# The bias of the second expert layer added by TensorE, through one-hot weights, instead of by VectorE

## The chip, the cores and the metric

One core of one Trainium2 chip. The time is the device time of one launch in microseconds (us). The kernel before took 2806.39 us, the median of three runs.

## What is computed

Two transformer layers over 4096 tokens of 256 channels: linear attention, a mixture of experts, a second attention, a second mixture of experts. The change lies in the last one. Each token goes to 2 of 8 experts of width 684, each with a bias on its two input products:

```python
def _moe_forward(x, centroid, Wg, bg, W1, b1, W2, b2):
    xs = x.reshape(T, D)                       # T = 4096, D = 256
    ...                                        # distances to 8 centroids, top 2, softmax weights we
    for e in range(E):                         # E = 8, H = 684
        h = jax.nn.silu(xs @ Wg[e] + bg[e]) * (xs @ W1[e] + b1[e])
        out = out + we[:, e:e + 1] * (h @ W2[e] + b2[e])
    return out.reshape(x.shape)
```

## The kernel before

The program is a row of stages. Each stage is a block in which the five engines run their own instruction lists, tied by semaphores, and ends with a barrier of all engines. The stages that matter here, in order: `attention` for the second half of the tokens, `attention_out` (names `ao_...`), `route` (`rt_...`), `experts1` (`ex_...`) and `combine` (`cb_...`). An earlier stage of the first layer, `experts0`, has the same shape as `experts1`, without biases. In the first layer its tiles have the same names `ex_...`, so line numbers tell the two apart: L1047 to L1118 are `experts0`, L1935 to L2051 are `experts1`.

`attention_out` projects the attention output (transposes L1775, products L1786), computes norms on ScalarE and VectorE, and adds the residual rows `ao_x` (L1835). Its SyncE queue issues two loads of `ao_x` (L1758), then the loads of the weights of four experts into `wide_wgu` and `wide_w2b` (L1889 to L1892), and then the last two loads of `ao_x`, of which the first waits for the first addition on L1835.

`experts1` works on 71 tiles of 128 rows, each tile of one expert. For one tile:

- POOL gathers 128 rows of 256 numbers by an indirect DMA (L1001) into one of four buffers `ex_xg`.
- TensorE (PE) turns them (L1951, two instructions), ScalarE copies them to `ex_xT` (L1998).
- PE multiplies with the two input matrices of the expert (L1962). The 684 columns of each are cut in three groups `n` of 228. Group `n` gives 456 columns, gate and value side by side, in PSUM bank `n` of `ex_psH`. Each group is two `matmul` calls, and each f32 call is two instructions, so there are 12 instructions for a tile.
- VectorE (DVE) adds the bias (L2032, 128x456), result in `ex_bias`; ScalarE takes the SiLU of the gate half (L2006); DVE multiplies both halves to `ex_h` (L2037).
- PE turns `ex_h` (L1973, 6 instructions), ScalarE and DVE copy it out (L2012, L2044), PE multiplies with the output matrix (L1985, 12 instructions), DVE weighs the result (L2051), and POOL scatters it (L1007).

PE's list is software pipelined by three tiles: in one step it turns tile t, does L1962 of tile t-1, L1973 of tile t-2 and L1985 of tile t-3. PE may overwrite bank `n` of `ex_psH` once DVE's addition has read it (semaphore `added`). The bias of the tile's expert comes from SyncE: for each tile it reads the expert number and broadcasts the rows of `bg` and `b1` over 128 partitions by two DMAs (L1935, 342 KB each), into two buffers. The DVE addition writes its result over the bias in the same buffer.

Of the kernel before, what the change touches and what calls it, by code (L numbers as in the profile page):

```python
# [23 lines left out]
P = 128  # L24
# [1867 lines left out]
        sp.dma_start(k.w2b[HP:HP + 1, e, HK - 1, :], a["L1_ffn_b2"][e:e + 1, :]).then_inc(k.w_in[e], 16)  # L1892


def experts1(nc, k, a):


    G2 = 2 * HW
    with Stage(nc, "ex1") as s:
# [1 line left out]
        xg = s.sb("xg", [P, GR, C])  # L1901
        xT = s.sb("xT", [P, 2, KC, P])
        sg = s.sb("sg", [P, HG, HW])
        BR = 2
        bias = s.sb("bias", [P, BR, HG, 2, HW])
        h = s.sb("h", [P, 2, HG, HW])
        hT = s.sb("hT", [P, 2, HK, P])
        y = s.sb("y", [P, 2, C])
# [3 lines left out]
        psY = s.ps("psY", [P, BANK])  # L1912
        HB = HK // 2
        (x_turned, x_out, h_ready, gated, h_done, h_turned, hl_out, hr_out, y_ready,
         y_done, start, added) = (
            s.sem(v) for v in ("xturned", "xout", "hready", "gated", "hdone", "hturned", "hlout", "hrout", "yready",
                               "ydone", "start", "added"))
        bias_in = s.sems("biasin", BR)
        got, put = s.sems("got", GR), s.sems("put", 2)
        indexed, passed = s.sem("indexed"), s.sem("passed")  # L1920
        with nc.Block() as block:

            @block.gpsimd
            def _(pool):
                slot_transfers(pool, k, idx, odx, xg, y, got, put, x_turned, y_done, indexed, passed)

            @block.sync
            def _(sp):
                for st in steps(sp, NTILE, 4, 0):
                    t, r = st.tile(0), st.slot(0, BR)  # L1930
                    e = sp.value_load(k.tile_expert[0:1, ds(t, 1)], min_val=0, max_val=E - 1)

                    st.again(sp, h_done, (t - BR + 1) * HG)
                    for n, w in enumerate(("L1_ffn_bg", "L1_ffn_b1")):
                        sp.dma_start(bias[:, r, :, n, :], a[w][ds(e, 1), :].rearrange(  # L1935
                            "a (g c) -> (a g) c", g=HG).partition_broadcast(P)).then_inc(bias_in[r], 16)

            @block.tensor
            def _(pe):
                for e in range(E):  # L1940

                    pe.wait_ge(k.w_in[e], 16 * 4)
                pe.wait_ge(start, 2)
                for st in steps(pe, NTILE, 4, 3):
                    if st.on(0):
                        t, g, j = st.tile(0), st.slot(0, GR), st.slot(0, 2)
                        pe.wait_ge(got[g], st.lap(0, GR) * 16 + 16)

                        st.again(pe, x_out, t - 1)
                        for kk in range(KC):  # L1950
                            mm = pe.transpose(psX[:, j, kk * P:(kk + 1) * P], xg[:, g, kk * P:(kk + 1) * P],  # L1951
                                              k.ident[:, :])
                        mm.then_inc(x_turned, 1)
                    if st.on(1):
                        t, j = st.tile(1), st.slot(1, 2)
                        e = pe.value_load(k.tile_expert[0:1, ds(t, 1)], min_val=0, max_val=E - 1)
                        pe.wait_ge(x_out, t + 1)
                        for n in range(HG):

                            st.again(pe, added, t * HG - HG + n + 1)  # L1960
                            for kk in range(KC):
                                mm = pe.matmul(psH[:, n, 0:G2].rearrange("p (n c) -> p n c", n=2), xT[:, j, kk, :],  # L1962
                                               k.wgu[:, ds(e, 1), kk, :, n * HW:(n + 1) * HW].rearrange(
                                                   "p a n c -> p (a n) c"), start=(kk == 0), stop=(kk == KC - 1))
                            mm.then_inc(h_ready, 1)
                    if st.on(2):
                        t, j = st.tile(2), st.slot(2, 2)
                        pe.wait_ge(h_done, t * HG + HG)
                        for n, out in enumerate((hl_out, hr_out)):
                            st.again(pe, out, t)  # L1970
                            for m in range(HB):
                                g = n * HB + m
                                mm = pe.transpose(psG[0:HP, n, m * P:(m + 1) * P],  # L1973
                                                  h[:, j, g // 2, (g % 2) * HP:(g % 2 + 1) * HP], k.ident[:, :])
                            mm.then_inc(h_turned, 1)
                    if st.on(3):
                        t, j = st.tile(3), st.slot(3, 2)
                        e = pe.value_load(k.tile_expert[0:1, ds(t, 1)], min_val=0, max_val=E - 1)

                        st.again(pe, y_done, t)  # L1980
                        for g in range(HK):
                            if g % HB == 0:
                                pe.wait_ge((hl_out, hr_out)[g // HB], t + 1)
                            rows = HP + (g == HK - 1)
                            mm = pe.matmul(psY[:, 0:C], hT[0:rows, j, g, :],  # L1985
                                           k.w2b[0:rows, ds(e, 1), g, :].rearrange("p a c -> p (a c)"),
                                           start=(g == 0), stop=(g == HK - 1))
                        mm.then_inc(y_ready, 1)

            @block.scalar  # L1990
            def _(act):
                for st in steps(act, NTILE, 8, 2):
                    if st.on(0):
                        t, j = st.tile(0), st.slot(0, 2)
                        act.wait_ge(x_turned, t + 1)

                        st.again(act, h_ready, (t - 1) * HG)
                        act.activation(xT[:, j, :, :], psX[:, j, 0:C].rearrange("p (k c) -> p k c", k=KC),  # L1998
                                       ACT.Copy).then_inc(x_out, 1)
                    if st.on(1):  # L2000
                        t = st.tile(1)
                        for n in range(HG):
                            act.wait_ge(added, t * HG + n + 1)

                            st.again(act, h_done, t * HG - HG + n + 1)
                            act.activation(sg[:, n, :], bias[:, st.slot(1, BR), n, 0, :], ACT.Silu).then_inc(gated, 1)  # L2006
                    if st.on(2):
                        t, j = st.tile(2), st.slot(2, 2)
                        act.wait_ge(h_turned, t * 2 + 2)

                        st.again(act, y_ready, t - 1)
                        act.activation(hT[0:HP, j, HB:HK, :],  # L2012
                                       psG[0:HP, 1, 0:HB * P].rearrange("p (k c) -> p k c", k=HB),
                                       ACT.Copy).then_inc(hr_out, 1)

            @block.vector
            def _(dve):
# [4 lines left out]
                for st in steps(dve, NTILE, 4, 2):  # L2022
                    if st.on(0):
                        t, j = st.tile(0), st.slot(0, 2)

                        st.again(dve, h_turned, t * 2 - 2)
                        dve.wait_ge(bias_in[st.slot(0, BR)], st.lap(0, BR) * 32 + 32)
                        for n in range(HG + 1):
                            if n < HG:
                                dve.wait_ge(h_ready, t * HG + n + 1)  # L2030
                                hb = bias[:, st.slot(0, BR), n, :, :]
                                dve.tensor_tensor(hb, psH[:, n, 0:G2].rearrange("p (n c) -> p n c", n=2), hb,  # L2032
                                                  ALU.add).then_inc(added, 1)
                            if n:
                                m = n - 1
                                dve.wait_ge(gated, t * HG + m + 1)
                                dve.tensor_tensor(h[:, j, m, :], bias[:, st.slot(0, BR), m, 1, :], sg[:, m, :],  # L2037
                                                  ALU.mult).then_inc(h_done, 1)
                    if st.on(1):
                        t, j = st.tile(1), st.slot(1, 2)  # L2040
                        dve.wait_ge(h_turned, t * 2 + 1)
# [13 lines left out]
def program(nc, a, out):  # L2055
    k = Consts()
    top = Stage(nc, "top")
    with top:
# [52 lines left out]
        with Stage(nc, "l1") as l1:  # L2111
# [6 lines left out]
            for b in range(NB):  # L2118
                with Stage(nc, f"l1b{b}") as lb:
# [10 lines left out]
                    else:  # L2130
                        stacks.close()
                        wide.__enter__()
                        k.wgu = wide.sb("wgu", [P, E, KC, 2, F1], side="right")
                        k.w2b = wide.sb("w2b", [P, E, HK, C], side="right")
                        k.x = wide.sb("x", [P, NT, C], side="right")
                        k.w_in, k.x_in = wide.sems("win", E), wide.sem("xin")

                        def loads(sp):

# [2 lines left out]

                        attention_out(nc, k, b, k.x[:, TB:NT, :], None, loads)
        route(nc, k, "rt1", 1, k.cent, k.x, lambda sp: load_experts(sp, k, a, range(E // 2, E)))
        experts1(nc, k, a)
        combine(nc, k, "cb1", out.rearrange("b (p t) c -> p b t c", p=P))
        wide.close()

# [41 lines left out]
```

## Time and profile before

| | before |
|---|---|
| time, three runs | 2806.39, 3205.89, 2799.07 us |
| time of the profiled execution | 2806.39 us |
| span of the profiled execution | 2804.6 us |
| PE busy | 2296.6 us (82%) |
| DVE busy | 1277.7 us (46%) |
| ScalarE busy | 1502.7 us (54%) |
| `experts1`, first L1962 to last L1962 | 2183.0 to 2748.1 us |

How to read it: the span runs from the first to the last instruction of the execution that was profiled; that execution's time, 2806.39 us, is 1.8 us longer and is at the same time the median of the three. Engines work side by side, so a busy share says which engine could be the bound of a stage only when the stage is looked at by itself.

### The profile page before, as it was taken

What the parts mean: (1) busy time and instruction counts of PE and PEld (TensorE: products, weight loads), DVE (VectorE), ACT (ScalarE), POOL (GpSimd) and SP (SyncE); (2) the same over time, 40 slices, a digit from 0 to 9 for tenths busy, and PEclk for the clock granted to TensorE, in tenths of its full rate; (3) what the DMA queues carried; (4) which work ended last, traced back from release to release, by engine and by line L of the source; (5) the groups of instructions that cost most, each with busy time, mean ns of one, the idle gap of its engine ahead of it and who ended that gap; (6) DMA issues with size and microseconds to landing.
All of it is one profiled execution on the core that took longest, in us unless ns stands there. A gap on an engine that the chain in (4) does not pass through costs nothing. (4 is left out here: it accounts for less than half of the span.)

```text
span 2804.6 us, 41288 instructions
## 1 busy us (share of the span) xinstructions
PE 2296.6 (82%) x12824; PEld 1060.9 (38%) x12825; DVE 1277.7 (46%) x2770; ACT 1502.7 (54%) x2471; POOL 389.3 (14%) x633
## 2 busy tenths in 40 slices
PE   5986899608499999997557999999835899999993
PEld 3783455305112222223321222222223566666662
DVE  5566322276544444421564444443046444444444
ACT  2214333235189999997536999999854222222220
POOL 0020566520000000000000000000000222222220
PEclk9998999858599999999778999999968899999996
DMA  5001122351000000000200000000155444344445
GB/s 167 1 1 61 57 79 77 105 193 42 0 1 1 1 1 1 1 1 16 73 2 1 1 1 1 1 1 1 49 164 150 121 122 119 117 122 121 116 117 199
DMA packets 107335, 168.64 MB, mean 60 GB/s; under 512 B 9672, under 2 KB 82112, under 8 KB 107072
## 3 DMA queue, kind: packets, MB, share of 16 engines
q1 hardware_dynamic: 92416, 125.44, 14.6%
q0 software_dynamic: 13632, 37.24, 4.1%
q10 hardware_dynamic: 1152, 4.19, 0.4%
q8 instruction: 81, 1.33, 0.2%
q14 instruction: 54, 0.44, 0.1%
HBM read 125.15 MB, written 41.68 MB: 59 GB/s over the span
## 5 line engine op out<-in xcount | busy, mean ns | idle before, releaser
L1636 ACT ACTIVATE at_pexp<-at_psS 128x1024 f32<-128x1024 f32 x1024 | 972.1, 1023 | 198.1 <-PE at_psS L1551 186.1
L1650 DVE TENSOR_REDUCE at_mx<-at_psM 128x1 f32<-128x512 f32 x512 | 353.9, 691 | 547.4 <-PE at_psM L1578 547.1
L1565 PE MATMUL at_psO<-at_pexp,at_vst 128*32 128x512 f32 x4096 | 547.2, 606 | 0.9 <-ACT at_pexp L1636 0.9
L1551 PE MATMUL at_psS<-l1c_QT,l1c_KT 64*128 64x512 f16 x2048 | 463.2, 386 | 55.9 <-ACT at_pexp L1636 40.9
L1962 PE MATMUL ex_psH<-wide_wgu,ex_xT 128*128 x852 | 340.2, 550 | 0.1
L1578 PE MATMUL at_psM<-at_ksumT,l1c_QT 64*128 64x512 bf16 x512 | 215.3, 421 | 67.5 <-DVE at_mx L1650 58.6
L2006 ACT ACTIVATE ex_sg<-ex_bias 128x228 f32<-128x228 f32 x213 | 83.7, 393 | 287.6 <-DVE ex_bias L2032 287.6
L1578 PEld LDWEIGHTS at_psM<-at_ksumT,l1c_QT 64*128 64x128 f16 x512 | 48.1, 94 | 471.8 <-DVE at_mx L1650 239.9
L2032 DVE TENSOR_TENSOR ex_bias<-ex_psH,ex_bias 128x456 f32<-128x456 f32 x213 | 134.8, 633 | 199.2 <-PE ex_psH L1962 198.2
L1551 PEld LDWEIGHTS at_psS<-l1c_QT,l1c_KT 64*128 64x128 f16 x2048 | 97.7, 93 | 321.9 <-ACT at_pexp L1636 312.0
L1962 PEld LDWEIGHTS ex_psH<-wide_wgu,ex_xT 128*128 128x128 f32 x852 | 157.3, 191 | 138.7 <-issue 138.6
L1985 PE MATMUL ex_psY<-wide_w2b,ex_hT 114*128 (+1 forms) x852 | 196.0, 379 | 0.7 <-DVE ex_y L2051 0.7
L1007 POOL DMA_INDIRECT expert_rows<-ex_y,ex_odx x142 | 140.4, 989 | 397.8 <-issue 286.3
L1985 PEld LDWEIGHTS ex_psY<-wide_w2b,ex_hT 114*128 114x128 f32 (+1 forms) x852 | 156.3, 190 | 19.8 <-issue 1.3
L1001 POOL DMA_INDIRECT ex_xg<-normed,ex_idx x142 | 139.7, 984 | 112.0 <-POOL ex_odx L992 96.9
L1057 PE MATMUL ex_psH<-l_w,ex_xT 128*128 x284 | 141.9, 623 | 5.3 <-issue 2.3
L1527 POOL COPY at_vst<-l1c_V 128x512 f32<-128x512 f32 x16 | 9.7, 611 | 910.4 <-PE at_psO L1565 910.2
L1565 PEld LDWEIGHTS at_psO<-at_pexp,at_vst 128*32 128x32 f32 x4096 | 80.6, 108 | 130.3 <-issue 127.5
L266 PE MATMUL w_ps<-top_ident,w_raw 128*128 128x128 f32 x128 | 22.8, 318 | 116.3 <-DMA w_raw<-in_L_attn_Wq 90.2
L1118 DVE TENSOR_SCALAR ex_y<-ex_psY,top_wgt 128x256 f32<-128x256 f32 x71 | 34.3, 484 | 176.9 <-DMA expert_rows<-ex_y,ex_odx 95.4
L1998 ACT ACTIVATE ex_xT<-ex_psX 128x256 f32<-128x256 f32 x71 | 27.2, 384 | 158.5 <-PE ex_psX L1951 158.5
L1095 ACT ACTIVATE ex_hT<-ex_psG 128x256 f32<-128x256 f32 x71 | 27.3, 384 | 132.7 <-PE ex_psG L1066 132.7
(339 smaller groups left out, 2667.7 us busy)
## 6 DMA issues: line engine op xcount, KB each, us to landing
ex_bias<-in_L_ffn_bg SPq DMA_DIRECT2D x71, 342.0 KB, 4.6
ex_bias<-in_L_ffn_b SPq DMA_DIRECT2D x71, 342.0 KB, 5.1
normed<-rt_area SPq DMA_DIRECT2D x16, 512.0 KB, 2.6
lm_y<-expert_rows SPq DMA_DIRECT2D x16, 512.0 KB
cb_y<-expert_rows SPq DMA_DIRECT2D x16, 512.0 KB, 10.4
w_raw<-in_L_ffn_w SPq DMA_DIRECT2D x24, 256.0 KB, 4.4
wide_wgu<-in_L_ffn_Wg SPq DMA_DIRECT2D x8, 684.0 KB
wide_wgu<-in_L_ffn_W SPq DMA_DIRECT2D x8, 684.0 KB
```

The source lines that it names most:

```text
L1001: pool.indirect_dma_start(xg[:, g, :], None, k.xn_d, bass.IndirectOffsetOnAxis(idx[:, g, :], 0)).then_inc(got[g], 16)
L1007: pool.indirect_dma_start(k.y_d, bass.IndirectOffsetOnAxis(odx[:, j, :], 0), y[:, j, :], None).then_inc(put[j], 16)
L1057: mm = pe.matmul(psH[:, j, :], xT[:, j, kk, :], k.w13[:, ds(e, 1), kk, :].rearrange("p a c -> p (a c)"), start=(kk == 0), stop=(kk == KC - 1))
L1551: mm = pe.matmul(psS[:, n, hh * BANK:(hh + 1) * BANK], k.KT[r, p, kt * P:(kt + 1) * P], k.QT[r, p, c * BANK:(c + 1) * BANK], start=True, s ...
L1565: mm = pe.matmul(psO[g * VW:(g + 1) * VW, y, :], vst[:, p % 2, hh, kt, :], pexp[:, y * 2 + n, hh * BANK:(hh + 1) * BANK], start=(kt == 0), ...
L1578: pe.matmul(psM[:, :], k.QT[r, p, t * P:(t + 1) * P], ksumT[r, p % 2, :], start=True, stop=True).then_inc(maxed, 1)
L1636: act.activation(pexp[:, u % 4, :], psS[:, u % 2, :], ACT.Exp, scale=D ** -0.5 / (QS * QS)).then_inc(raised, 1)
L1650: dve.tensor_reduce(mx[:, n:n + 1], psM[:, :], AX.X, ALU.max).then_inc(reduced, 1)
L1962: mm = pe.matmul(psH[:, n, 0:G2].rearrange("p (n c) -> p n c", n=2), xT[:, j, kk, :], k.wgu[:, ds(e, 1), kk, :, n * HW:(n + 1) * HW].rearr ...
L1985: mm = pe.matmul(psY[:, 0:C], hT[0:rows, j, g, :], k.w2b[0:rows, ds(e, 1), g, :].rearrange("p a c -> p (a c)"), start=(g == 0), stop=(g == ...
L2006: act.activation(sg[:, n, :], bias[:, st.slot(1, BR), n, 0, :], ACT.Silu).then_inc(gated, 1)
L2032: dve.tensor_tensor(hb, psH[:, n, 0:G2].rearrange("p (n c) -> p n c", n=2), hb, ALU.add).then_inc(added, 1)
```

## The change

A new stage, `prepare_biases`, runs between `attention` and `attention_out`. It loads both bias tables (8 experts) three times, into partitions 0 to 7, 32 to 39 and 64 to 71 of a zeroed buffer, and lets DVE split every f32 number in three bf16 parts, one part for each group of partitions, in `k.bias` (128 x 1368, bf16). POOL builds `k.pick` (128 x 8 x 128, bf16): for expert e, ones in rows e, 32+e and 64+e, zeros elsewhere. A product of `pick[e]` and `bias` therefore gives the bias row of expert e on all 128 rows.

In `experts1`, PE starts each group `n` with one such bf16 product of 456 columns, and the f32 products add onto it in PSUM. The bias DMAs, SyncE's list, the buffers `ex_bias` and the DVE addition are gone. ScalarE's SiLU and DVE's product read PSUM directly, and PE may overwrite bank `n` when that DVE product is done (`h_done`).

```diff
+def prepare_biases(nc, k, a):
+    with Stage(nc, "lw") as s:
+        raw = s.sb("raw", [P, HG, 2, HW])
+        part = s.sb("part", [P, 2, HG * 2 * HW], BF16)
...
+            def _(sp):
+                sp.wait_ge(cleared, 1)
+                for q in range(3):
+                    for n, w in enumerate(("L1_ffn_bg", "L1_ffn_b1")):
+                        sp.dma_start(raw[32 * q:32 * q + E, :, n, :],
+                                     a[w].rearrange("e (g c) -> e g c", g=HG)).then_inc(b_in, 16)
...
+            def _(pool):
+                pool.memset(k.pick[:, :, :], 0.0).then_inc(picked, 1)
+                pool.wait_ge(picked, 1)
+                for q in range(3):
+                    pool.affine_select(out=k.pick[32 * q:32 * (q + 1), :, :], in_=k.pick[32 * q:32 * (q + 1), :, :],
+                                       compare_op=ALU.not_equal, fill=1.0, base=0, pattern=[[-1, E], [0, P]],
+                                       channel_multiplier=1).then_inc(picked, 1)
...
+            def _(dve):
+                ser = Serial(dve, chain)
+                dve.memset(raw[:, :, :, :], 0.0).then_inc(cleared, 1)
+                ser(dve.memset(k.bias[:, :], 0.0))
+                dve.wait_ge(b_in, 16 * 6)
+                flat = raw[:, :, :, :].rearrange("p g n c -> p (g n c)")
+                ser(dve.tensor_copy(part[:, 0, :], flat))
+                ser(dve.tensor_copy(k.bias[0:32, :], part[0:32, 0, :]))
+                ser(dve.tensor_tensor(flat, flat, part[:, 0, :], ALU.subtract))
+                ser(dve.tensor_copy(part[:, 1, :], flat))
+                ser(dve.tensor_copy(k.bias[32:64, :], part[32:64, 1, :]))
+                ser(dve.tensor_tensor(k.bias[64:96, :], flat[64:96, :], part[64:96, 1, :], ALU.subtract))
...
-            @block.sync
-            def _(sp):
-                for st in steps(sp, NTILE, 4, 0):
-                    t, r = st.tile(0), st.slot(0, BR)
-                    e = sp.value_load(k.tile_expert[0:1, ds(t, 1)], min_val=0, max_val=E - 1)
-                    st.again(sp, h_done, (t - BR + 1) * HG)
-                    for n, w in enumerate(("L1_ffn_bg", "L1_ffn_b1")):
-                        sp.dma_start(bias[:, r, :, n, :], a[w][ds(e, 1), :].rearrange(
-                            "a (g c) -> (a g) c", g=HG).partition_broadcast(P)).then_inc(bias_in[r], 16)
...
-                            st.again(pe, added, t * HG - HG + n + 1)
+                            st.again(pe, h_done, t * HG - HG + n + 1)
+                            pe.matmul(psH[:, n, 0:G2], k.pick[:, ds(e, 1), :].rearrange("p a c -> p (a c)"),
+                                      k.bias[:, n * G2:(n + 1) * G2], start=True, stop=False)
...
-                                                   "p a n c -> p (a n) c"), start=(kk == 0), stop=(kk == KC - 1))
+                                                   "p a n c -> p (a n) c"), start=False, stop=(kk == KC - 1))
...
-                            act.wait_ge(added, t * HG + n + 1)
+                            act.wait_ge(h_ready, t * HG + n + 1)
-                            act.activation(sg[:, n, :], bias[:, st.slot(1, BR), n, 0, :], ACT.Silu).then_inc(gated, 1)
+                            act.activation(sg[:, n, :], psH[:, n, 0:HW], ACT.Silu).then_inc(gated, 1)
...
-                        dve.wait_ge(bias_in[st.slot(0, BR)], st.lap(0, BR) * 32 + 32)
-                        for n in range(HG + 1):
-                            if n < HG:
-                                dve.wait_ge(h_ready, t * HG + n + 1)
-                                hb = bias[:, st.slot(0, BR), n, :, :]
-                                dve.tensor_tensor(hb, psH[:, n, 0:G2].rearrange("p (n c) -> p n c", n=2), hb,
-                                                  ALU.add).then_inc(added, 1)
-                            if n:
-                                m = n - 1
-                                dve.wait_ge(gated, t * HG + m + 1)
-                                dve.tensor_tensor(h[:, j, m, :], bias[:, st.slot(0, BR), m, 1, :], sg[:, m, :],
-                                                  ALU.mult).then_inc(h_done, 1)
+                        for n in range(HG):
+                            dve.wait_ge(gated, t * HG + n + 1)
+                            dve.tensor_tensor(h[:, j, n, :], psH[:, n, HW:2 * HW], sg[:, n, :],
+                                              ALU.mult).then_inc(h_done, 1)
```

## Rows read from the trace of the kernel before

**Rows 1.** Windows: length; busy (count) PE, PEld, DVE, ACT, POOL; clock, DMA share, GB/s

```profile
2300.00:2400.00 100.00, 100.00 (x397) 65.92 (x396) 47.32 (x98) 23.73 (x62) 28.42 (x50) 1.00 0.43 121
...
2176.00:2178.00 2.00, 0.00 (x0) 0.00 (x0) 0.00 (x0) 0.00 (x0) 1.21 (x3) 0.50 0.86 234
```

**Rows 2.** Groups by line, 2200 to 2700 us: busy us, mean ns | idle

```profile
L1962 PE MATMUL ex_psH<-wide_wgu,ex_xT 128*128 x746 | 295.7, 546 | 0.0
...
L2032 DVE TENSOR_TENSOR ex_bias<-ex_psH,ex_bias 128x456 f32<-128x456 f32 x186 | 117.7, 633 | 162.1 <-PE ex_psH L1962 162.1
```

**Rows 3.** Timeline of PE (start us, length us), one tile in the middle of `experts1`

```profile
2405.54 4.75 PE L1962 MATMUL ex_psH<-wide_wgu,ex_xT 128*128 x12
2410.13 0.82 PE L1973 MATMUL ex_psG<-top_ident,ex_h 128*114 128x128 f32 x6
2410.78 2.76 PE L1985 MATMUL ex_psY<-wide_w2b,ex_hT 114*128 x12
2413.38 0.38 PE L1951 MATMUL ex_psX<-top_ident,ex_xg 128*128 128x128 f32 x2
2413.60 4.75 PE L1962 MATMUL ex_psH<-wide_wgu,ex_xT 128*128 x12
```

**Rows 4.** Timeline of PE, a stage where f16 products stand between f32 ones

```profile
657.57 1.03 PE L1376 MATMUL sh_psV<-l1w_wqkv,sh_vT 128*128 128x256 f32 x4
658.43 0.61 PE L1387 MATMUL sh_psS<-top_identh,sh_stq 128*128 128x128 f16 x8
658.88 0.61 PE L1387 MATMUL sh_psS<-top_identh,sh_stk 128*128 128x128 f16 x8
659.33 0.39 PE L1363 MATMUL sh_psT<-top_ident,sh_v 128*128 128x128 f32 x2
```

**Rows 5.** Timeline: second gather and first input product, `experts1`, then `experts0`

```profile
2173.97 0.98 POOL L1001 DMA_INDIRECT ex_xg<-normed,ex_idx  x1 [0.82 <-POOL ex_idx L987]
...
2182.98 7.42 PE L1962 MATMUL ex_psH<-wide_wgu,ex_xT 128*128 x12
...
295.02 0.97 POOL L1001 DMA_INDIRECT ex_xg<-normed,ex_idx  x1 [0.80 <-POOL ex_idx L987]
...
298.75 3.77 PE L1057 MATMUL ex_psH<-l_w,ex_xT 128*128 x4 [0.27 <-issue]
```

**Rows 6.** Groups of DVE and POOL by shape, whole span, columns as in rows 2

```profile
L1825 DVE TENSOR_SCALAR wide_x<-wide_x 128x1024 f32<-128x1024 f32 x4 | 2.8, 694 | 8.6 <-ACT wide_x L1869 8.6
...
L1835 DVE TENSOR_TENSOR wide_x<-wide_x,ao_x 128x1024 f32<-128x1024 f32 x4 | 4.9, 1217 | 9.0 <-DMA ao_x<-stream 9.0
...
L1418 DVE CAST sh_stk<-sh_qk 128x256 f16<-128x256 f32 x32 | 9.1, 284 | 0.0
...
L1347 POOL MEMSET sh_stq<- 128x2048 f16 x2 | 3.6, 1804 | 233.3 <-POOLq L74 187.1 <-POOLq L2153 46.2
...
L181 POOL TENSOR_SCALAR_AFFINE_SELECT top_blockdiag<-top_blockdiag 128x128 f32<-128x128 f32 x1 | 0.4, 388 | 0.1
```

**Rows 7.** DMA issues of the whole span: size, median us from issue to landing

```profile
sh_v<-tangents SPq DMA_DIRECT2D x32, 128.0 KB, 2.1
```

**Rows 8.** Timeline, end of `attention` and all that bounds `attention_out`

```profile
2021.79 0.49 DVE L1692 TENSOR_TENSOR l1b_O<-at_psX,at_inv 128x128 f32<-128x128 f32 x2
...
2023.38 0.80 SPq L1758 DMA_DIRECT2D ao_x<-stream  x2
...
2024.41 3.62 PE L1786 MATMUL ao_psU<-l_wo,ao_oT 128*128 128x256 f32 x8 [0.25 <-ACT ao_oT L1848]
...
2028.31 1.89 PE L1786 MATMUL ao_psU<-l_wo,ao_oT 128*128 128x256 f32 x8
...
2066.93 1.23 DVE L1835 TENSOR_TENSOR wide_x<-wide_x,ao_x 128x1024 f32<-128x1024 f32 x1
...
2071.29 1.63 SPq L1758 DMA_DIRECT2D ao_x<-stream  x2
...
2081.17 1.23 DVE L1835 TENSOR_TENSOR wide_x<-wide_x,ao_x 128x1024 f32<-128x1024 f32 x1 [9.01 <-DMA ao_x<-stream]
```

More of the change, by code:

```diff
@@ L1892, in load_experts, with experts1 @@
         sp.dma_start(k.w2b[HP:HP + 1, e, HK - 1, :], a["L1_ffn_b2"][e:e + 1, :]).then_inc(k.w_in[e], 16)
-def experts1(nc, k, a):
+def prepare_biases(nc, k, a):
+    with Stage(nc, "lw") as s:
+        cleared, b_in = s.sem("cleared"), s.sem("bin")
+        picked, chain = s.sem("picked"), s.sem("chain")
+        raw = s.sb("raw", [P, HG, 2, HW])
+        part = s.sb("part", [P, 2, HG * 2 * HW], BF16)
+        with nc.Block() as block:
+            @block.sync
+            def _(sp):
[4 more added lines that the diff above has]
+                                     a[w].rearrange("e (g c) -> e g c", g=HG)).then_inc(b_in, 16)
+            @block.gpsimd
+            def _(pool):
[5 more added lines that the diff above has]
+                                       channel_multiplier=1).then_inc(picked, 1)
+            @block.vector
+            def _(dve):
[10 more added lines that the diff above has]
+                ser(dve.tensor_tensor(k.bias[64:96, :], flat[64:96, :], part[64:96, 1, :], ALU.subtract))
+def experts1(nc, k):
     G2 = 2 * HW
@@ L1903, in experts1 @@
         sg = s.sb("sg", [P, HG, HW])
-        BR = 2
-        bias = s.sb("bias", [P, BR, HG, 2, HW])
         h = s.sb("h", [P, 2, HG, HW])
@@ L1914, in experts1 @@
         (x_turned, x_out, h_ready, gated, h_done, h_turned, hl_out, hr_out, y_ready,
-         y_done, start, added) = (
+         y_done, start) = (
             s.sem(v) for v in ("xturned", "xout", "hready", "gated", "hdone", "hturned", "hlout", "hrout", "yready",
-                               "ydone", "start", "added"))
-        bias_in = s.sems("biasin", BR)
+                               "ydone", "start"))
         got, put = s.sems("got", GR), s.sems("put", 2)
@@ L2134, in program @@
                         k.w2b = wide.sb("w2b", [P, E, HK, C], side="right")
+                        k.bias = wide.sb("bias", [P, HG * 2 * HW], BF16, side="right")
+                        k.pick = wide.sb("pick", [P, E, P], BF16, side="right")
                         k.x = wide.sb("x", [P, NT, C], side="right")
                         k.w_in, k.x_in = wide.sems("win", E), wide.sem("xin")
+                        prepare_biases(nc, k, a)
                         def loads(sp):
@@ L2144, in program @@
         route(nc, k, "rt1", 1, k.cent, k.x, lambda sp: load_experts(sp, k, a, range(E // 2, E)))
-        experts1(nc, k, a)
+        experts1(nc, k)
         combine(nc, k, "cb1", out.rearrange("b (p t) c -> p b t c", p=P))
```

## The prediction, made before the changed kernel had run

> **What bounds the kernel now.** I read the windows view first, to find which engine is full in the stage that the change touches. In `experts1` PE is busy for all of 100 us, while DVE is at 47, ScalarE at 24 and the DMA engines at 43% of their time [rows 1]. Then the groups by line: DVE's bias addition (L2032) takes 633 ns and is preceded by 162.1 us of idle time in 500 us, all of it ended by PE's L1962, and L1962 itself waits 0.0 us [rows 2]. DVE waits for PE, and PE waits for nobody. "Busy" is modelled for matmuls, so I checked it with starts. One tile in the timeline goes from 2405.54 to 2413.60, 8.06 us, and splits by starts into 4.59 us for the 12 instructions of L1962, 0.65 for the 6 of L1973, 2.60 for the 12 of L1985 and 0.22 for the 2 of L1951 [rows 3]. That is 0.382 us per 456 columns, 0.217 per 256, 0.108 per 128: all the same 0.84 ns per column. There is no gap in the tile. The stage is 71 such tiles of PE streaming, and any column added on PE is added to the time.
>
> **What is removed in the loop.** The DVE addition, 213 times 633 ns (three a tile), and the wait of ScalarE and DVE behind it lie beside PE's work: worth nothing in the steady loop. The slack is a whole tile: PE needs `h_done` for a bank only one tile (8 us) after it filled it, and L1973 comes one step behind. So the later release of the bank (after SiLU and product instead of after the addition) costs nothing either. If that cover were gone, each group would wait about 1 us. SiLU and product from PSUM instead of `ex_bias` stay on engines that are half idle: nothing. The bias DMAs, 2 x 342 KB a tile, share the DMA engines with the gathers, which is also hidden in the steady loop, since the gather runs four buffers ahead. At the last tile PE is still the one that is waited for, so I count nothing there.
>
> **Where the bias DMAs do cost: the start of the stage.** When `experts1` begins, PE has nothing to do until two gathers have landed. SyncE issues four bias broadcasts at once, next to the first gathers; the DMA engines are at 86% while PE is at 0 [rows 1]. From the issue of the second gather (2173.97) to the first L1962 (2182.98) it takes 9.0 us; the same distance in `experts0`, where no bias is loaded, is 298.75 - 295.02 = 3.7 us [rows 5]. The weights of the experts had landed earlier (the DMA engines stood empty just before the stage), so the gather is what is late. With the broadcasts gone I expect the `experts0` distance: **-5.3 us**. The bounds are -5.3 and 0.
>
> **What is added in the loop.** 213 bf16 products of 456 columns, with one weight load each. No row has this shape. Lower bound: 456 columns at 2.4 GHz, the granted clock being 1.00 in this stage [rows 1], are 190 ns, 40.5 us in all. Nearest row: 16 f16 products of 128 columns, each with its own weight load, take from 658.43 to 659.33, 0.90 us for 2048 columns, 0.44 ns per column [rows 4]; 456 columns are 200 ns, 42.7 us. In the same rows the change from f32 to f16 and back is free: the f16 products start 0.86 us after the four f32 products of 256 columns (4 x 0.215), and the f32 transposes start right behind. A dynamic address adds register work on PE's queue, which lies under products of 380 ns. I take the middle, **+41.6 us**. On the Trainium skill: its page TensorE: Matmul & The Clock Gate (Back-to-back issue gap) gives, for a stream of weight loads and matmuls, about 81 ns at 128 columns and 131 at 512. By the row it is 56 ns at 128 columns [rows 4], so the trace disagrees at this size. By the page's figures 456 columns would be about 125 ns and the added products an estimated 27 us, which would make the sum about 15 us smaller; the row decides.
>
> **The new stage.** It lies alone between `attention` and `attention_out`, so its length counts in full. A stage boundary: DVE ends about 2022.3 and the next stage's SyncE starts at 2023.38 [rows 8], 1.1 us; one more of these, seen from DVE, about 0.9. DVE zeroes 1368 f32 numbers: a copy-like pass over 1024 f32 takes 694 ns [rows 6], so about 0.9 us. Then six small DMAs: two issues take 0.80 us [rows 8], so the sixth starts 2.2 us after the first (with gaps 2.4), and a 128 KB load lands after 2.1 us [rows 7]: 4.5 us. Then DVE's chain of six. Slope and start-up of a one-input pass: 256 elements cast in 284 ns, 1024 in 694, so 1368 in about 0.88 us, four times 3.5 us. The two subtractions: 1024 elements in 1217 ns [rows 6], 1368 in 1.58 us, 3.2 us together. Waits between them 0.2. In all 0.9 + 0.9 + 4.5 + 6.9 = **+13.2 us**. POOL's part runs beside this: zeroing 1024 numbers is half of 1804 ns; one select of 128 elements takes 388 ns [rows 6], so one of 1024 lies between 0.9 us (the slope of the memset) and 3.1 (eight times), three of them 2.7 to 9.3. POOL ends between 5 and 11 us after the start, under the 13. Bounds for the stage: 11 (DMAs that land sooner, narrow copies faster) and 18 (POOL and DVE in each other's way, next part).
>
> **The clock behind the new stage.** PE idles about 15 us there. In [rows 5] PE comes back from an idle stretch and needs 7.42 us for 12 instructions that take 4.75 in [rows 3]: 2.7 us lost. `attention_out` already pays most of this: its first eight L1786 span 3.62 us against 1.89 for later ones [rows 8], 1.7 lost. About 1 us more, then, and it is covered: PE's part is not what `attention_out` ends on. The third load of `ao_x` is issued at 2071.29, when SyncE has got its weight loads off, although the addition that it waits for was done at 2066.93 + 1.23 = 2068.16, 3.1 us earlier; and DVE then waits 9.01 us for that load [rows 8]. A delay of PE up to 3.1 us costs nothing; beyond it, each us costs up to one us.
>
> **Sum.** 2804.6 + 41.6 + 13.2 - 5.3 = 2854.1 us of span; the profiled execution's time is 1.8 us above its span and equals the median, so 2855.9, rounded 2856 us, 49.5 us or 1.8% slower. A measurement of this kernel can tell about 2% from no change (56 us), so the likeliest case counts as no change that can be told, though I expect it to be a loss.
>
> **Rivals.**
> 1. *bf16 between f32 is not free in this loop.* In [rows 4] the switches are two in 1.8 us; here they are six a tile, at the start of accumulations, and the 190 ns product must cover the weight load of the f32 product behind it, which the profile draws as 190 ns long. A stall of s ns per group adds 0.213 s us. From 31 ns on the total passes 2%; at 50 ns it is 2866, at 100 ns 2877. Against it: the transposes in [rows 3] follow each other at 0.108 us with f32 weight loads, so a load needs less than that. Chance 0.14, and this is the case on the other side.
> 2. *DVE and POOL block each other in the new stage.* If POOL's selects, up to 9.3 us long in all, hold up DVE's chain, the chain starts not 6.3 but up to 11 us after the start: 2861. The Trainium skill's page SBUF — State Buffer (Who interferes with whom) says that the two share a port pair that one instruction holds exclusively; no row of before shows the two side by side in such work. Chance 0.12.
> 3. *The first gathers do not come sooner*, because their 9 us have another cause: no gain at the start, 2861. Against it stands `experts0` with 3.7. Chance 0.10.
> 4. *The addition was on the path after all*, and the loop gets shorter: it would have to free 633 ns a group to gain. PE's 0.0 us of waiting in front of L1962 and the gapless tile speak against it. If half of the added 0.2 us per group came back, 2835; for 2% faster, 0.5 us per group would have to come back beyond the price of the product. Chance 0.04, of which 0.01 for faster by over 2%.
>
> **How the numbers follow.** The likeliest case has 0.60; its own range is 2850 to 2862 (40.5 + 11 - 5.3 to 42.7 + 18 - 5.3, rounded, with a few us for the spread of a time). To hold 8 in 10 the range goes from 2848 to 2869: it takes in rivals 2 and 3 and the lower part of rival 1, and leaves out a large stall, a loop that gets shorter, and two of the costs at their upper ends together. Slower by over 2% needs rival 1 from 31 ns on (0.10 of its 0.14) or two of the smaller mishaps together (0.12): 0.22. Faster 0.01, within 2% 0.77.
>
> **What the changed profile would show.** The loop: a tile of 8.06 + 3 x 0.195 = 8.65 us by starts, L1962's group of 15 instructions in about 5.2 us, PE still at 100%. Rival 1 shows as a tile of over 8.75. DVE in the stage falls from 47% to about 22%, and is still waiting. The new stage: about 13 us from the end of `attention` to the start of `attention_out` beyond the present 1.1; rival 2 shows as idle time of DVE with POOL as the last to end before it. The start: the second gather to the first input product in about 4 us instead of 9. `attention_out`: from SyncE's first `ao_x` to the last addition as long as now, with DVE still waiting for the load. The forecast would be wrong by its own terms if the price of the product were not near 0.2 us, since it is multiplied by 213.

## The result: 1.7% slower, and where the time went

The changed kernel takes 2849.48 us (median of four runs, 2848.67 to 2850.63). The kernel before, measured beside it, took 2799.07, 2799.27, 2806.39 and 3205.89 us; the ratio leaves out the last of these, which stands far from all others, and the other three have a mean of 2801.6. The ratio is 1.0171, 95% interval [1.0151, 1.0192]: slower beyond doubt, and within 2%. Forecast were 2856 us, which was a ratio of 1.0176 to the execution that the sum was made against, and a range of 2848 to 2869.

The profiled execution of the changed kernel took 2849.29 us with a span of 2847.6. The page's busy line of it, to be held against the table ahead of the change:

```profile
PE 2335.3 (82%) x13037; PEld 1086.1 (38%) x13038; DVE 1163.7 (41%) x2565; ACT 1503.8 (53%) x2471; POOL 393.4 (14%) x637
```

PE has 213 instructions more and is busy 38.7 us longer; DVE lost 205 instructions and 114 us; the span grew all the same. In the changed kernel the input product is L1993, the bias product L1990, DVE's product L2060, the turns of the gathered rows L1980. The windows view, and the groups by line from 2250 to 2750 us (columns as in [rows 1] and [rows 2]):

```profile
2300.00:2400.00 100.00, 100.00 (x411) 66.51 (x410) 24.75 (x58) 22.76 (x58) 26.16 (x45) 1.00 0.09 30
```

```profile
L1993 PE MATMUL ex_psH<-wide_wgu,ex_xT 128*128 x695 | 294.2, 546 | 0.0
...
L2060 DVE TENSOR_TENSOR ex_h<-ex_psH,ex_sg 128x228 f32<-128x228 f32 x174 | 68.9, 396 | 252.1 <-ACT ex_sg L2037 252.1
...
L1990 PE MATMUL ex_psH<-wide_bias,wide_pick 128*128 128x456 bf16 x174 | 61.8, 355 | 0.0
```

PE is at 100% as in [rows 1], DVE at 25% instead of 47%, the DMA engines at 9% instead of 43%. Half of DVE's work and four fifths of the DMA time are gone, and PE is as full as before. One tile on PE:

```profile
2408.49 0.38 PE L1980 MATMUL ex_psX<-top_ident,ex_xg 128*128 128x128 f32 x2
2408.71 0.35 PE L1990 MATMUL ex_psH<-wide_bias,wide_pick 128*128 128x456 bf16 x1
2408.90 1.69 PE L1993 MATMUL ex_psH<-wide_wgu,ex_xT 128*128 x4
2410.43 0.36 PE L1990 MATMUL ex_psH<-wide_bias,wide_pick 128*128 128x456 bf16 x1
2410.62 1.69 PE L1993 MATMUL ex_psH<-wide_wgu,ex_xT 128*128 x4
2412.15 0.36 PE L1990 MATMUL ex_psH<-wide_bias,wide_pick 128*128 128x456 bf16 x1
2412.35 1.69 PE L1993 MATMUL ex_psH<-wide_wgu,ex_xT 128*128 x4
2413.88 0.82 PE L2004 MATMUL ex_psG<-top_ident,ex_h 128*114 128x128 f32 x6
2414.53 2.76 PE L2016 MATMUL ex_psY<-wide_w2b,ex_hT 114*128 x12
2417.13 0.38 PE L1980 MATMUL ex_psX<-top_ident,ex_xg 128*128 128x128 f32 x2
```

Read the starts, not the lengths: the profile gives the bias product 0.35 us, but the next f32 product starts 0.19 us after it. From L1980 to L1980 the tile takes 2417.13 - 2408.49 = 8.64 us, against 8.06 in [rows 3]; L1993's groups still take 1.53 (three of them 4.59), so the three bias products are the whole difference, 0.193 us each.

The new stage, with what is ahead of it and behind it (start us, length us):

```profile
2021.42 0.49 DVE L1692 TENSOR_TENSOR l1b_O<-at_psX,at_inv 128x128 f32<-128x128 f32 x2
2022.69 0.95 POOL L1915 MEMSET wide_pick<- 128x1024 bf16 x1 [129.39 <-POOLq L74]
2023.04 1.20 DVE L1926 MEMSET lw_raw<- 128x1368 f32 x1 [1.13 <-PEq L74]
2023.81 3.39 POOL L1919 TENSOR_SCALAR_AFFINE_SELECT wide_pick<-wide_pick 32x1024 bf16<-32x1024 bf16 x3 [0.16 <-POOL wide_pick L1915]
2024.27 0.84 SPq L1910 DMA_DIRECT2D lw_raw<-in_L_ffn_bg  x1
...
2028.45 0.67 SPq L1910 DMA_DIRECT2D lw_raw<-in_L_ffn_b  x1
2030.75 0.87 DVE L1930 CAST lw_part<-lw_raw 128x1368 bf16<-128x1368 f32 x1 [5.79 <-DMA lw_raw<-in_L_ffn_b]
2031.66 0.50 DVE L1931 COPY wide_bias<-lw_part 32x1368 bf16<-32x1368 bf16 x1
2032.20 1.58 DVE L1932 TENSOR_TENSOR lw_raw<-lw_raw,lw_part 128x1368 f32<-128x1368 f32 x1
...
2035.26 1.57 DVE L1935 TENSOR_TENSOR wide_bias<-lw_raw,lw_part 32x1368 bf16<-32x1368 f32 x1
2037.75 0.82 SPq L1758 DMA_DIRECT2D ao_x<-stream  x2
```

From the last L1692 to the first load of `ao_x` it takes 16.33 us; before it took 2023.38 - 2021.79 = 1.59 [rows 8]. The stage costs 14.7 us. It is made up of 0.95 us for one more stage boundary, 1.20 for the zeroing, 6.5 for the loads and 6.1 for DVE's chain. POOL is done by 2027.2, long ahead of DVE's chain, and each select takes 1.1 us.

The start of `experts1`:

```profile
2185.09 0.97 POOL L1001 DMA_INDIRECT ex_xg<-normed,ex_idx  x1 [0.83 <-POOL ex_idx L987]
...
2188.80 0.56 PE L1990 MATMUL ex_psH<-wide_bias,wide_pick 128*128 128x456 bf16 x1 [0.16 <-issue]
```

3.71 us from the second gather to the first product, where it was 9.01 [rows 5].

Cut at six marks that both kernels have, the spans compare as follows. Each stretch starts at the mark of the line above it. The last column is experiment 4 (below), which is the kernel before in all but the start of `experts1`.

| stretch, us | before | changed | difference | late-bias experiment |
|---|---|---|---|---|
| last L1692 to first `ao_x` load | 1.59 | 16.33 | +14.7 | 1.57 |
| to the first row of `route` on DVE (L323) | 63.80 | 61.43 | -2.4 | 61.85 |
| to the second gather of `experts1` | 86.79 | 85.91 | -0.9 | 85.90 |
| to the first product of `experts1` | 9.01 | 3.71 | -5.3 | 3.61 |
| to the last scatter | 577.30 | 616.62 | +39.3 | 577.31 |
| to the end | 44.32 | 42.18 | -2.1 | 42.22 |

With -0.4 us ahead of the first mark the differences add up to the 43.0 us between the two spans.

### The profile page after: what moved, and what is told of

The parts are those of the page before. It is cut to its first block and busy times, and to the rows that moved or that the text cites. A ratio compares the mean times of both kernels' runs of the same rounds, so it can differ in the third digit from the quotient of the medians.

```text
span 2847.6 us, 40824 instructions
## 1 busy us (share of the span) xinstructions
PE 2335.3 (82%) x13037; PEld 1086.1 (38%) x13038; DVE 1163.7 (41%) x2565; ACT 1503.8 (53%) x2471; POOL 393.4 (14%) x637
## 5 line engine op out<-in xcount | busy, mean ns | idle before, releaser
L1551 PE MATMUL at_psS<-l1c_QT,l1c_KT 64*128 64x512 f16 x2048 | 463.2, 386 | 55.9 <-ACT at_pexp L1636 40.7
L1993 PE MATMUL ex_psH<-wide_wgu,ex_xT 128*128 x852 | 361.7, 547 | 0.0
L2037 ACT ACTIVATE ex_sg<-ex_psH 128x228 f32<-128x228 f32 x213 | 77.0, 361 | 286.3 <-PE ex_psH L1993 286.3
L2060 DVE TENSOR_TENSOR ex_h<-ex_psH,ex_sg 128x228 f32<-128x228 f32 x213 | 84.3, 396 | 317.3 <-ACT ex_sg L2037 317.3
L1993 PEld LDWEIGHTS ex_psH<-wide_wgu,ex_xT 128*128 128x128 f32 x852 | 162.2, 190 | 124.6 <-issue 122.9
```

What stands on the lines that cost most here:

```text
L1551: mm = pe.matmul(psS[:, n, hh * BANK:(hh + 1) * BANK], k.KT[r, p, kt * P:(kt + 1) * P], k.QT[r, p, c * BANK:(c + 1) * BANK], start=True, s ...
L2037: act.activation(sg[:, n, :], psH[:, n, 0:HW], ACT.Silu).then_inc(gated, 1)
L2060: dve.tensor_tensor(h[:, j, n, :], psH[:, n, HW:2 * HW], sg[:, n, :], ALU.mult).then_inc(h_done, 1)
```

## Experiments

**1. The bias product twice.** The second one starts the bank anew, so the result is the same.

```diff
                             pe.matmul(psH[:, n, 0:G2], k.pick[:, ds(e, 1), :].rearrange("p a c -> p (a c)"),
+                                      k.bias[:, n * G2:(n + 1) * G2], start=True, stop=True)
+                            pe.matmul(psH[:, n, 0:G2], k.pick[:, ds(e, 1), :].rearrange("p a c -> p (a c)"),
                                       k.bias[:, n * G2:(n + 1) * G2], start=True, stop=False)
```

> The changed kernel with the bias product issued twice in each group (the second one overwrites the first, so the result stays the same). Theory of terms: 213 more products at 0.193 us, one tile 8.64 + 0.58 = 9.22 us by starts, time of the changed kernel + 41 us, about 2890. Rival 'the product is partly hidden, and the change lost its time elsewhere': less than 30 us more, tile below 9.1. Rival 'the switch between bf16 and f32 costs': two bf16 products in a row have one switch for two, so the second costs clearly less than the first.

2890.21 us, ratio to before 1.032 [1.0303, 1.0337], 40.7 us above the changed kernel; about 41 were forecast. In the timeline of PE:

```profile
2404.96 0.35 PE L1990 MATMUL ex_psH<-wide_bias,wide_pick 128*128 128x456 bf16 x1
2405.16 0.35 PE L1992 MATMUL ex_psH<-wide_bias,wide_pick 128*128 128x456 bf16 x1
2405.35 1.69 PE L1995 MATMUL ex_psH<-wide_wgu,ex_xT 128*128 x4
...
2414.18 0.35 PE L1990 MATMUL ex_psH<-wide_bias,wide_pick 128*128 128x456 bf16 x1
```

The tile is 2414.18 - 2404.96 = 9.22 us, and the first and the second product both take 0.19 to 0.20 us. The change added one product and two switches of number format to a group; this experiment adds a product and no switch. Both additions cost 0.193 us a group (8.06 to 8.64, and 8.64 to 9.22 us a tile), so the switches cost nothing that can be read, which rules out the rival with the stall.

**2. No bias product.** The bias of the two input products is left out of the result; all else of the change stays.

```diff
-                            pe.matmul(psH[:, n, 0:G2], k.pick[:, ds(e, 1), :].rearrange("p a c -> p (a c)"),
-                                      k.bias[:, n * G2:(n + 1) * G2], start=True, stop=False)
...
-                                                   "p a n c -> p (a n) c"), start=False, stop=(kk == KC - 1))
+                                                   "p a n c -> p (a n) c"), start=(kk == 0), stop=(kk == KC - 1))
```

> The changed kernel without the bias products; the first f32 product of a group starts the accumulation, so the two input biases are left out of the result. All else stays, the new stage too. Theory of terms: the tile goes back to 8.06 us, as before the change, although DVE's addition and all bias DMAs are gone: time of the changed kernel - 41, about 2808 us. Rival 'the addition or the bias DMAs were on the loop's path': tile below 8.0 us, 2790 to 2803 us.

2811.22 us, ratio 1.0039 [1.0024, 1.0053]; about 2808 were forecast. The timeline of PE:

```profile
2408.54 4.75 PE L1991 MATMUL ex_psH<-wide_wgu,ex_xT 128*128 x12
2413.13 0.82 PE L2002 MATMUL ex_psG<-top_ident,ex_h 128*114 128x128 f32 x6
2413.78 2.76 PE L2014 MATMUL ex_psY<-wide_w2b,ex_hT 114*128 x12
2416.38 0.38 PE L1980 MATMUL ex_psX<-top_ident,ex_xg 128*128 128x128 f32 x2
2416.60 3.61 PE L1991 MATMUL ex_psH<-wide_wgu,ex_xT 128*128 x9
```

(The last line is cut by the end of the window.) The tile takes 8.06 us, to the hundredth what it took in [rows 3], with DVE's 213 additions and 142 broadcasts of 342 KB gone. This is the plainest proof that removing that work gained nothing in the loop. From the first product to the last scatter it takes 575.9 us against 616.6 in the changed kernel: the 213 products are worth 40.7 us, 0.191 each. By medians it is 38.3 us; the profiled execution, at 2807.31, lies below the median of its kernel.

**3. The new stage alone**, put into the kernel before, its tables used by nobody (they are allocated inside the stage, since they and the bias buffers together do not fit).

```diff
+        k.bias = s.sb("bias", [P, HG * 2 * HW], BF16)
+        k.pick = s.sb("pick", [P, E, P], BF16)
...
+                        prepare_biases(nc, k, a)
```

> The kernel before with the new stage put in at its place, its two tables held in the stage only and used by nobody. Theory of terms: 14.7 us more from the end of attention to the start of attention_out (as read in the changed kernel), time before + 13 to 15. Rival 'the stage also shortens attention_out and the end of the kernel' (the changed kernel's profile has attention_out 2.4 us and the last stage 2.1 us shorter): before + 10 or less, with the same two stretches short again. If those two stretches differ only by the execution, they come out as before here.

2817.16 us, ratio 1.0062 [1.0043, 1.0081], 16.3 us above the 2800.86 us of the kernel before in the same comparison; by the interval 12 to 23. That is a little over the 13 to 15 that were forecast, and the rival's 10 or less lies outside the interval. The profile has 15.96 us from the last L1692 to the first load of `ao_x`, 14.4 more than before. The two stretches that looked shorter in the changed kernel are 61.6 and 42.2 us here. The forecast had them come out as before, and they did not; but they are just as short in experiment 4, which has no new stage. So it is not the stage that shortens them: the one profiled execution of the kernel before was long there.

**4. The first broadcasts held back.** The kernel before, with one wait more.

```diff
+                    if isinstance(t, int) and t == 0:
+                        sp.wait_ge(x_turned, 2)
                     st.again(sp, h_done, (t - BR + 1) * HG)
```

> The kernel before; SyncE waits, ahead of its first bias broadcast only, until PE has turned two tiles (x_turned at 2). Same result. Theory 'the first broadcasts hold up the first gathers': second gather to first L1962 falls from 9.0 to about 3.7 us, and PE works at its slow clock for a shorter time, so 5 to 7 us less than the kernel before, which would make it faster than both kernels. Rival 'the gathers are late for another cause': 9 us stay, no gain, and the bias of the first tile comes later, 0 to 3 us slower.

2796.26 us, ratio 0.9985 [0.9975, 0.9995]. The timeline:

```profile
2170.16 0.98 POOL L1001 DMA_INDIRECT ex_xg<-normed,ex_idx  x1 [0.82 <-POOL ex_idx L987]
...
2173.77 6.47 PE L1964 MATMUL ex_psH<-wide_wgu,ex_xT 128*128 x12
2173.89 0.41 SPq L1937 DMA_DIRECT2D ex_bias<-in_L_ffn_bg  x1
...
2181.15 4.85 PE L1964 MATMUL ex_psH<-wide_wgu,ex_xT 128*128 x12 [0.69 <-DVE ex_bias L2034]
```

3.61 us instead of 9.01: the four broadcasts that SyncE issued beside the two gathers were the cause of the delay, in the kernel before itself. (Three of them were issued ahead of the second gather there, the fourth at 2174.02, 0.05 us behind its start.) 0.69 us are given back, because the first addition now waits for its bias, and PE for the addition. The medians differ by 4.6 us, a little less than the 5 to 7 that were forecast. In experiment 3, which has the four broadcasts as well, the same distance is 8.44 us, so the delay itself differs from one execution to the next by some 0.6 us.

**5. Held back until one tile is turned.**

```diff
+                    if isinstance(t, int) and t == 0:
+                        sp.wait_ge(x_turned, 1)
```

> The kernel before; SyncE waits ahead of its first bias broadcast until PE has turned one tile (x_turned at 1) instead of two. Theory 'broadcasts hold up gathers that are in flight': the first gather lands early, the second one shares the DMA engines with the broadcasts again, so second gather to first L1962 lies between 3.6 and 9 us (about 5 to 6), but the first bias is there sooner, and the wait of 0.7 us that PE has for DVE's first addition goes. In all 2 to 5 us less than before, no better than with the wait for two tiles. Rival 'only the first gather matters': 3.6 us and 5 us less than before.

2796.17 us, ratio 0.9977 [0.9969, 0.9986]. The timeline of PE; the second gather was issued at 2174.61:

```profile
2175.47 0.66 PE L1953 MATMUL ex_psX<-top_ident,ex_xg 128*128 128x128 f32 x2 [7.93 <-DMA ex_xg<-normed,ex_idx]
2177.42 0.69 PE L1953 MATMUL ex_psX<-top_ident,ex_xg 128*128 128x128 f32 x2 [1.29 <-DMA ex_xg<-normed,ex_idx]
2178.19 6.59 PE L1964 MATMUL ex_psH<-wide_wgu,ex_xT 128*128 x12
```

2178.19 - 2174.61 = 3.58 us, and the median is 5.6 us below the 2801.80 us of the kernel before in this comparison. My theory had 5 to 6 us of distance and a gain of 2 to 5, because the second gather would share the DMA engines with the broadcasts. It missed in both; the rival's 3.6 and 5 us were right in their numbers. The first broadcast was issued at 2176.33, 1.7 us behind the second gather and 1.1 us ahead of its first use, and held up nothing. From what lag on a gather is safe was not measured. PE's wait of 0.69 us for DVE's first addition is gone, as forecast.

**6. Only the second tile's broadcasts held back.**

```diff
+                    if isinstance(t, int) and t == 1:
+                        sp.wait_ge(x_turned, 2)
```

> The kernel before; the broadcasts of tile 0 go out at once, as before, and only those of tile 1 wait until PE has turned two tiles. Half of the broadcast traffic stands beside the first gathers. Theory 'the gathers queue behind the broadcast bytes': about half of the delay goes, second gather to first L1962 about 6 us, 2 to 4 us less than before. Rival 'any broadcast in flight delays the gathers in full': 8 to 9 us and no gain.

2797.97 us, ratio 0.9983 [0.9974, 0.9991]. The second gather was issued at 2171.09:

```profile
2174.52 0.66 PE L1953 MATMUL ex_psX<-top_ident,ex_xg 128*128 128x128 f32 x2 [10.49 <-DMA ex_xg<-normed,ex_idx]
2175.76 0.69 PE L1953 MATMUL ex_psX<-top_ident,ex_xg 128*128 128x128 f32 x2 [0.58 <-DMA ex_xg<-normed,ex_idx]
2176.53 7.04 PE L1964 MATMUL ex_psH<-wide_wgu,ex_xT 128*128 x12
```

5.44 us, where about 6 were forecast, and 3.8 us less in the median, within the 2 to 4 of the forecast; the rival's 8 to 9 us are out. With half of the broadcasts 3.6 of the 5.4 us of delay are gone, two thirds (in one execution each). Experiments 4 to 6 are all a little faster than the kernel before, by 3.8 to 5.6 us in their medians. Their intervals lie below 1 and overlap one another, so the gain is real and which wait is best is open.

## Why the forecast of the time held, and which steps missed

The time held because the stage was read rightly: PE is full, so the removed work is worth nothing and 213 products cost their streaming time. That the sum of the terms is also within 1 us of the change is partly luck: by the table the stage cost 1.5 us more than forecast, the products 0.9 less, and a gain of 1.4 at the start of `experts1` was not counted.

- **What bounds the stage.** PE, streaming without a gap. Shown by experiment 2: with the removed work gone and nothing added, the tile stays at 8.06 us. The rival with the addition on the path is out, and the cost of nothing for SiLU and product from PSUM, for the broadcasts in the loop and for the later release of the banks holds too. One figure of that rival was off: to be 2% faster, 0.5 us per group would have had to come back in all, which is 0.3 beyond the price of the product.
- **The price of a product.** Forecast 0.195 us, 41.6 in all; measured 0.193 by starts, 40.7 us by experiment 1. The nearest row, f16 transposes at 0.44 ns per column, was slightly dear, since it spreads a fixed part of about 3 ns over 128 columns and not over 456. The Trainium skill's page TensorE: Matmul & The Clock Gate (Back-to-back issue gap) has two figures. For an isolated product it has the columns at 2.4 GHz plus 2.5 ns, an estimate of 192.5 ns for 456 columns; the trace agrees, with 193 ns by starts and 191 by experiment 2. For streams of weight loads and products it has 131 ns at 512 columns; the stream here, 193 ns at 456 columns, does not come near it, nor does experiment 1.
- **The new stage.** Forecast 13.2 us, measured 14.7, inside the bounds of 11 and 18 but with three terms off, not all the same way. The six small loads took 6.5 us from the first issue to the start of the chain instead of 4.5: an issue took 0.67 to 0.84 us, where I had taken 0.40 from loads of 512 KB. The zeroing took 1.20 instead of 0.9: its price was taken from a copy-like pass, while the kernel before has small zeroings of f32 by DVE, 85 ns for 32 numbers and 165 ns for 128, whose slope gives 1.20 us for 1368. DVE's chain took 6.1 us instead of 6.9, since the two narrow bf16 copies took 0.50 us and not 0.88; the forecasts for the wide cast (0.88, measured 0.87) and the subtraction (1.58) were met within a hundredth.
- **The start of `experts1`.** Forecast -5.3 us from the distance in `experts0`, measured -5.30, and its cause shown by experiments 4 to 6. (The hundredths agree by luck, as experiment 3 has 8.44 us for the 9.01.) Without this term the sum would have been 1.95%, just under the 2%. I had not counted a second, smaller effect: the first 12 products took 7.42 us before [rows 5], but 6.03 in experiment 2 and 6.47 in experiment 4. PE starts at the lower granted clock, 0.50, after its idle stretch, and fewer of its first products are slow when the gathers come early; why was not tried further. It is the reason why the stretch to the last scatter grew by 39.3 us and not by 40.7.
- **The clock behind the new stage.** This step was wrong, without harm to the sum. The forecast had PE come back slower and lose about 1 us more at the head of `attention_out` than before. The rows, before and then changed:

```profile
2023.10 1.06 PE L1775 MATMUL ao_psT<-top_ident,l1b_O 128*128 128x128 f32 x8 [1.64 <-PEq L74]
...
2027.87 0.60 PE L1775 MATMUL ao_psT<-top_ident,l1b_O 128*128 128x128 f32 x4
```

```profile
2037.79 1.94 PE L1775 MATMUL ao_psT<-top_ident,l1b_O 128*128 128x128 f32 x8 [16.69 <-PEq L74]
...
2039.56 2.71 PE L1786 MATMUL ao_psU<-l_wo,ao_oT 128*128 128x256 f32 x8
...
2042.11 0.60 PE L1775 MATMUL ao_psT<-top_ident,l1b_O 128*128 128x128 f32 x4
```

The eight turns take 1.94 us instead of 1.06, but the first eight products 2.71 instead of the 3.62 of [rows 8]. From the first turn to the ninth it takes 4.32 us, where it was 4.77: PE lost 0.45 us less than before, not 1 us more. In both kernels the granted clock falls to 0.50 (1.2 GHz) at about 2024. Before, it stood there for 3.4 us, and PE worked through all but a gap in it; in the changed kernel it stood there for 17.1 us, and PE worked in the last 3.3 of them. So the slow work was about as long, and only came earlier in PE's list. The end of the stage waits for its third load as before:

```profile
2081.16 1.23 DVE L1835 TENSOR_TENSOR wide_x<-wide_x,ao_x 128x1024 f32<-128x1024 f32 x1
...
2084.01 1.32 SPq L1758 DMA_DIRECT2D ao_x<-stream  x2
...
2093.17 1.23 DVE L1835 TENSOR_TENSOR wide_x<-wide_x,ao_x 128x1024 f32<-128x1024 f32 x1 [6.78 <-DMA ao_x<-stream]
```

The load is issued 1.6 us after the addition that it waits for (2082.39), where it was 3.1 us before. DVE waits 6.78 us for it instead of 9.01.
- **POOL and DVE in each other's way.** No: POOL ends 3.5 us ahead of DVE's chain. Only DVE's two zeroings ran beside it, and neither side was slowed: the wide zeroing took what the slope of small ones gives, and the three selects took 1.083 to 1.087 us, the first beside the zeroings and the last beside nothing. The rule of the Trainium skill's page SBUF — State Buffer (Who interferes with whom), that one instruction holds the shared ports alone, is neither borne out nor contradicted for DVE's casts and subtractions, since none of them ran beside POOL.
- **The base of the sum.** This is where 5.5 of the 6.5 us between 2856 and 2849.5 lie. The execution that was profiled before took 2806.39 us, and the sum was made against it; it was the median of its three runs only because the 3205.89 us run is one of them. The kernel before has a median of 2800.86 in 14 runs beside experiments 1 to 4 and 2801.8 in 23 beside experiments 5 and 6. The table shows where that execution was long: in `attention_out`, in `route` and in `combine`, 2.0, 0.9 and 2.1 us more than experiment 4 has in the same code. Two of these show in DVE's waits for DMAs: 9.01 against 7.00 us for the third load of `ao_x`, and 21.4 against 19.1 us for the rows that `combine` loads. Why they were longer in that execution is not shown. The change itself, taken against 2800.9, is 48.6 us (47.9 by the ratio of 1.0171 at the top, 42 to 54 by its interval); forecast were 49.5.

The chances put 0.77 on a change within 2%. The upper end of the range, 2869, was held open for a stall and for the other rivals, and the runs show none of them.

## What to carry to other kernels

Here work moved off a half-idle engine onto the engine that is full cost its whole streaming time, though it removed three times as much elsewhere; ask first what the full engine gains, and in this loop it was nothing. Read matmul prices from the distance between starts in a stream (0.193 us here for a row that says 0.355). Look at the head of a stage by itself: DMAs issued beside the one that everybody waits for cost 5.4 us here, though the same DMAs were free in the loop, and one wait in front of them was a cheaper cure than a new algorithm.

## What the runs showed of the hardware that was not expected

- A load of 8 rows in 24 pieces of 912 bytes took SyncE 0.67 to 0.84 us to issue, longer than the 0.40 us of a load of 512 KB.
- Indirect gathers beside broadcasts: with four broadcasts of 342 KB issued beside two gathers the second came into use 5.4 us later than without (4.8 in experiment 3), with two of them 1.8 us later; broadcasts issued 1.7 us behind the second gather delayed it by nothing (3.58 against 3.61 us).
- The new stage made PE's idle time ahead of `attention_out` 16.7 us instead of 1.6, and yet PE's work there at the lower granted clock was no longer: 3.3 against 3.4 us.
- Starting a PSUM accumulation with a bf16 product and going on in f32 cost nothing beyond the columns: 0.193 us, and the f32 products behind it kept their 0.382 us each.
